# Second layer: the six key and query pieces of a load pair laid over every sixth row instead of 16 neighbouring rows

## The diff under test

The row of piece n, channel e goes from 16n + e to 6e + n, for the queries and for the keys alike, so the matmuls contract over the same 96 rows in another order. Sizes, counts and the order of all transfers and instructions stay as they are.

```diff
                 else:
                     heads = slice(hg % 2 * 4 * HD, (hg % 2 + 1) * 4 * HD)
                     for n, (q_part, k_part) in enumerate(PRODUCTS):
-                        slot = slice(HD * n, HD * (n + 1))
+                        slot = slice(n, len(PRODUCTS) * HD, len(PRODUCTS))
                         sp.dma_start(QT[u % 2][slot, :, cols], d["qp"][q_part, hg // 2, heads, rows]
                                      .rearrange("(j e) t -> e j t", j=4)).then_inc(arrived, 16)
                         sp.dma_start(KZ[u % 2][slot, :, cols], d["kp"][k_part, hg // 2, heads, rows]
                                      .rearrange("(j e) t -> e j t", j=4)).then_inc(arrived, 16)
```

## What the kernel has to compute

```python
qk = x @ w_attn.T + b_attn
q, k = jnp.split(qk, 2, axis=-1)
q, k, v = (_heads(q), _heads(k), _heads(x))
scores = jnp.einsum('bhqd,bhkd->bhqk', q, k) * scale
scores = jnp.where(causal, scores, -jnp.inf)
y_ar = jnp.einsum('bhqk,bhkd->bhqd', jax.nn.softmax(scores, axis=-1), v)
...
return routed.reshape(b, s, h) + shared_out     # the experts, on the same normalised x
```

## The kernel as it stood

| | |
|---|---|
| time, median of 3 runs | 2949.11 us (2942.04 to 2951.33) |
| the profiled execution | 2949.86 us, span 2948.1 us |
| TensorE matmul busy | 2579.5 us (87%) |
| VectorE busy | 2301.8 us (78%) |
| ScalarE busy | 1577.3 us (54%) |
| hardware DMA queue, share of 16 engines | 42.0% |
| second layer starts | about 1593 us |

### One profiled run, no edit

How to read it: one execution, slowest core, us unless ns; L and a number is a source line. 1 busy time by engine, 2 the same in 40 slices (tenths; PEclk the granted TensorE clock), 3 DMA queues, 4 the chain that set the end, 5 groups by cost and what they waited for, 6 DMA issues and landing times. The chain is left out here.

```text
span 2948.1 us, 50432 instructions
## 1 busy us (share of the span) xinstructions
PE 2579.5 (87%) x16541; PEld 1276.3 (43%) x16658; DVE 2301.8 (78%) x5728; ACT 1577.3 (54%) x3344; POOL 678.6 (23%) x862
## 2 busy tenths in 40 slices
PE   3538999999999999984785599999999999998699
PEld 2412454544444444320553233334455544542388
DVE  4868888888888887864577598888888888887366
ACT  1424566666666666763332155556666666666311
POOL 3247010101010101354212360010001010106554
PEclk8869999999999999997898599999999999999899
DMA  7574454534243423122787841413346362614664
GB/s 250 201 228 147 133 173 135 167 114 147 96 128 96 128 95 121 60 81 66 232 283 178 188 138 28 66 40 64 51 116 128 104 151 78 145 42 145 183 184 135
DMA packets 408908, 386.30 MB, mean 131 GB/s; under 512 B 108753, under 2 KB 362354, under 8 KB 407634
## 3 DMA queue, kind: packets, MB, share of 16 engines
q1 hardware_dynamic: 395490, 347.62, 42.0%
q0 software_dynamic: 13168, 35.55, 3.8%
HBM read 245.93 MB, written 137.12 MB: 130 GB/s over the span
## 5 line engine op out<-in xcount | busy, mean ns | idle before, releaser
L1357 ACT ACTIVATE layer_probs<-layer_score 128x512 f32<-128x512 f32 (+3 forms) x2560 | 1260.8, 534 | 823.6 <-PE layer_score L1583 698.1
L1436 DVE TENSOR_REDUCE layer_peaks<-layer_max 128x1 f32<-128x512 f32 x1536 | 974.8, 683 | 119.0 <-PE layer_max L1616 104.6
L1583 PE MATMUL layer_score<-layer_QT,layer_KZ 98*128 98x512 bf16 (+7 forms) x2485 | 797.6, 353 | 56.2 <-ACT layer_probs L1357 39.9
L1616 PE MATMUL layer_max<-layer_KZ,layer_QT 128*128 128x512 bf16 (+6 forms) x2518 | 764.4, 355 | 66.8 <-DMA layer_KZ<-kp 20.7
L1600 PE MATMUL layer_sums<-layer_probs,layer_V 128*32 128x512 f32 (+3 forms) x5120 | 575.2, 545 | 35.5 <-POOL layer_probs L1315 33.7
L1439 DVE CUSTOM_DVE_ANT_0 layer_max<-layer_max,layer_reach 128x128 f32<-128x128 f32 (+3 forms) x1024 | 483.5, 512 | 122.1 <-PE layer_max L1616 112.3
L1583 PEld LDWEIGHTS layer_score<-layer_QT,layer_KZ 128*128 128x128 bf16 (+1 forms) x2560 | 227.5, 98 | 523.3 <-ACT layer_probs L1357 348.9
L1315 POOL TENSOR_SCALAR_AFFINE_SELECT layer_probs<-layer_probs 128x512 f32<-128x512 f32 x256 | 164.6, 645 | 1140.9 <-ACT layer_probs L1357 1140.2
L1616 PEld LDWEIGHTS layer_max<-layer_KZ,layer_QT 128*128 128x128 bf16 (+1 forms) x2560 | 242.8, 98 | 423.1 <-DVE layer_peaks L1436 108.8
L1600 PEld LDWEIGHTS layer_sums<-layer_probs,layer_V 128*32 128x32 f32 x5120 | 118.8, 109 | 271.3 <-issue 203.4
L1685 PE MATMUL layer_work<-layer_w,layer_hT 128*128 128x256 f32 x536 | 159.6, 384 | 0.7 <-DVE layer_hn L1495 0.6
(11 more groups left out here) (282 smaller groups left out, 2775.4 us busy)
## 6 DMA issues: line engine op xcount, KB each, us to landing
layer_w<-in_L_ffn_w SPq DMA_DIRECT2D x134, 512.0 KB, 4.2
xs<-zeros SPq DMA_DIRECT2D x36, 256.0 KB, 3.6
layer_QT<-qp SPq DMA_DIRECT2D x48, 192.0 KB, 12.0
layer_KZ<-kp SPq DMA_DIRECT2D x48, 192.0 KB, 12.9
layer_eg<-in_L_ffn_experts_gate SPq DMA_DIRECT2D x72, 128.0 KB, 2.2
layer_eu<-in_L_ffn_experts_up SPq DMA_DIRECT2D x72, 128.0 KB, 2.3
layer_ed<-in_L_ffn_experts_down SPq DMA_DIRECT2D x72, 128.0 KB, 2.2
layer_slot_x<-xs SPq DMA_DIRECT2D x18, 512.0 KB, 4.6
```

Of the source, the lines that this page charges most:

```text
L1357: nc.scalar.activation(probs[:, m // 4 % QUADS, j, q0:TOK], score_b[m % SCORE_BANKS][:, q0:TOK], ACT.Exp)\
L1436: nc.vector.tensor_reduce(peaks[:, 4 * t + j, ch:ch + 1], max_b[k % MAX_BANKS][:], AX_X, ALU.max)\
L1583: nc.tensor.matmul(dst[:, q0:TOK], keys, queries, start=True, stop=True).then_inc(score_full, 1)
L1616: nc.tensor.matmul(dst[:, 0:w], queries, keys, start=True, stop=True).then_inc(peak_full, 1)
```

## Measured

The kernel now needs 1.0% less time.

The changed kernel takes 2919.32 us (median of 4 runs, 2914.17 to 2921.63) where the kernel before takes 2949.2 us (2942.04 to 2951.33): ratio 0.9897, 95% interval [0.9878, 0.9916], which is 25 to 36 us. The profiled execution took 2919.8 us.

The account below looks back on a forecast made before the run. The prediction took TensorE to bound most of the second layer, and slow loads queued ahead of the values to bound its start. Its one term gave 2949 - 18 = 2931 us, 2921 to 2947 in 8 of 10 cases.

Parts of the forecast that it names:

- Loads on spread rows pass about twice as fast: Loads queued ahead of the second layer's first values: some 25 us for what took 50.
- The start of the layer gains 18 us, out of a wait of 22: Second layer's start: earlier values shorten TensorE's 22.20 us wait for the first mask; gain taken as 18 us.
- Faster loads pay only in the start of the layer: Second layer: TensorE mostly at nine tenths or more, only the very first key or query load waited for; no gain elsewhere.
- moved the values some 20 us ahead: Second layer's start: values arrive near 1630 instead of 1651.69 us, and everything behind them moves up about 20 us.
- The sum: Whole kernel: the 18 us at the second layer's start is the only gain, 2949 to 2931 us.

## Afterwards

### Why the prediction was right about the start of the layer and too small in its sum

The main cause of the measured gain is that two transfers which stood behind the loads of keys and queries in SyncE's queue land earlier: the first values, for which TensorE stood 22.2 us and then 5.4, and a store of the experts' sums, for which VectorE stood 6.2 us and then not at all. That is shown from two sides. With the new rows the loads land in 5.1 us instead of 12.0 and both waits shrink. With the old rows, loads that land in 10.8 us and only the order of issue changed, so that neither transfer stands behind them, the kernel takes 2914.6 us, ratio 0.9887 [0.9861, 0.9913]; with the new rows it takes 2919.32 us, ratio 0.9897 [0.9878, 0.9916].

- *Loads on spread rows pass about twice as fast.* Right. The second layer's packets of 3072 B took a median of 451 ns before and 227 after (418 and 206 with the first layer's included). The 12 larger loads of a unit, 2.36 MB, began their packets over some 21 us before and some 11.5 after, 110 against 205 GB/s. The Trainium skill, "SBUF — State Buffer", section "Door 1: The DMA port swizzle", gives partitions 0 to 15 four ports and 104 GB/s measured at 1 MiB; the trace's 110 GB/s agree.
- *The start of the layer gains 18 us, out of a wait of 22.* Right: 17.8 us from the first load to the first value matmul. With the new rows for the first two units alone the kernel took 2930.95 us, 17.2 us less. But none of it came from an earlier issue: the values were issued 32.8 us after the layer's first load instead of 31.4, and were used by GpSimd 8 us later instead of 27. Among loads on spread rows SyncE issues in 0.59 us instead of 0.43, and this pace now holds the values back; with old rows and the loads of the second unit out of the way they were issued after 12.1 us and the wait vanished. So the match of the size is in part luck: the prediction had no term for the pace of issue, moved the values some 20 us ahead, where they moved 17.5, and took 18 by judgement.
- *Faster loads pay only in the start of the layer.* This is the step that failed. It rested on the fact that no load of keys or queries is waited for later, which is true, but not the question: what stands behind a load is delayed too. The wait of VectorE for the store, 6.2 us long, once, stood in the waits of the kernel before, with the store named and not the loads. With the new rows for units 2 to 7 alone the kernel took 2938.67 us, ratio 0.9966 [0.9956, 0.9977], 9.4 us less, and that wait was gone while the one at the start stayed at 21.8 us.
- *The sum.* 18 us were forecast, 24.8 to 36.0 measured (95% interval); 2919.32 us lies just below the forecast's lower bound of 2921. The start and the store make 17.8 + 6.1 = 23.9 us in the two traces, the two halves of the change run alone 26.6 us. From the layer's first load to GpSimd's spread of the values of unit 3 (of units 0 to 7, each four heads of one batch row), the stretch that holds both waits, the kernel took 387.3 us before (the same within 0.1 us in a second profile) and 363.2 with the new rows, 24.1 less; with the old rows and only the order changed 355.7, 31.6 less.
- *What stays open.* In the two profiled executions 5.6 us of the gain lie ahead of the layer's first load, in code that the change does not touch. Of these, 4.1 us also lie between two executions of the unchanged kernel, which began the layer at 1593.0 and at 1588.9 us. The rest is not shown to be chance: the three kernels with spread rows in the first two units began at 1586.5 to 1587.4 us, the five profiles with the old rows there at 1588.3 to 1593.0. Every kernel with spread rows gained more than that stretch lost, 9.4 against 6.4 us with the new rows for units 2 to 7 alone and 29.9 against 24.1 with the whole change, while old rows in a changed order gained 21.7 against 21.8 and 32.8 against 31.6. Runs of the kernel before alone spread over 2939.51 to 2955.18 us, so this may be chance, but a small effect of the spread rows outside the two waits is not ruled out.

### What to carry to other kernels

Where a queue is worked through in order, price a faster transfer by what stands behind it, not by who waits for it: go through the waits on all other transfers and look at what was issued just ahead of each. A transfer onto few neighbouring rows can be spread over rows where the order of a contraction is free, and the same gain may be had by moving the urgent transfers ahead of the bulk. Look also at the pace of issue, which takes over as the limit once the transfers are fast.

### What the runs showed of the hardware

- Spread rows slow SyncE's issue: 0.59 us per load against 0.43 for the same bytes on 16 neighbours, with a spacing of three as with one of six. It is the pace of the whole sequence and not the time of the single load: the token loads on all 128 rows (L1109), which the change leaves alone, also took 0.59 us where they stand among spread loads, and 0.43 among loads on neighbours.
- Spacing alone does not make a load fast. At a spacing of three, packets into rows 0 to 47 took 347 to 399 ns and into rows 48 to 95 221 to 240 ns, against 450 to 455 ns with neighbours (units 2 to 6) and a median of 227 at a spacing of six. Counted by the map in the Trainium skill, "SBUF — State Buffer", section "Door 1: The DMA port swizzle", an estimate, 16 rows at that spacing put up to three on one port in rows 0 to 47 and up to two in rows 48 to 95 and at a spacing of six, where neighbours put four. The order of the times agrees with it.
